# A three-stage vision tower on one core: the selective scan one period closer to its chunk, B and C spread by GpSimd, the short k-tiles in pairs

## The edit

- `out_proj` and `rows` of a chunk run two periods behind its k-tiles instead of three, and VectorE, ScalarE and TensorE get a new order within the period. Chunk 13 is finished inside the loop and belongs to the second batch, so the batches are 32, 24 and 9 tiles of rows (32, 20 and 13 before), and 11, 12 and 15 blocks (11, 10 and 17 before).
- B and C go to DRAM and back from GpSimd's queue, in four transfers of 32 partitions each; the scatters of the first batch are dealt over four periods between them.
- The 48-row k-tiles of an even chunk and of the odd one behind it are loaded to partitions 0 to 47 and 64 to 111, and multiplied one behind the other in the even period; the odd chunk starts its sum with it.
- The rows of the first 11 blocks are normalised by ScalarE instead of VectorE, and the first two blocks are transposed ahead of `project` of the last chunk.

```diff
@@ -35,7 +35,7 @@
 HW = HB * LP
 
 
-BATCH = [(0, 32), (32, 52), (52, NT)]
+BATCH = [(0, 32), (32, 56), (56, NT)]
 LAST = len(BATCH) - 1
 
 XR = 256
...
@@ -291,40 +294,15 @@
                 sp.dma_start(par[:, :], early).then_inc(s_const, 16)
 
             def load_rem(c):
-                if c >= 2:
-                    sp.wait_ge(s_ring_used, (SLOTS + 1) * (c - 1))
-                sp.dma_start(ring_rem[:, c % 2, :], x_rem[c]).then_inc(s_rem[c % 2], 16)
+                p, r = c // 2, CH * (c % 2)
+                if p >= 2:
+                    sp.wait_ge(s_ring_used, (SLOTS + 1) * (2 * (p - 2) + 1))
+                sp.dma_start(ring_rem[r:r + KR, p % 2, :], x_rem[c]).then_inc(s_rem[p % 2], 16)
 
             def load_slot(c, s):
                 if c >= 1:
                     sp.wait_ge(s_ring_used, (SLOTS + 1) * (c - 1) + s + 1)
                 sp.dma_start(ring[:, s, :], x_main[c, s]).then_inc(s_slot[s], 16)
-
-            def store_bc(k):
-                sp.wait_ge(s_bc_out, k + 1)
-                if k >= 2:
-                    sp.wait_ge(s_bin[k % 2], 32 * (k // 2))
-                    sp.wait_ge(s_cin[k % 2], 32 * (k // 2))
-                sp.dma_start(bcd[k % 2], bcs[:, :]).then_inc(s_bcw, 16)
-
-            def spread(k, kind, landed):
-
-                for half in range(2):
-                    j = (2 * half + kind) * NS
-                    src = bcd[k % 2, j:j + NS, :].rearrange("(o j) f -> o (j f)", o=1)
-                    sp.dma_start(bcr[CH * half:CH * half + CH, k % 2, kind * NS * FW:(kind + 1) * NS * FW],
-                                 src.broadcast_to([CH, NS * FW])).then_inc(landed, 16)
-
-            def spread_b(k):
-                sp.wait_ge(s_bcw, 16 * (k + 1))
-                if k >= 2:
-                    sp.wait_ge(s_dbu, k - 1)
-                spread(k, 0, s_bin[k % 2])
-
-            def spread_c(k):
-                if k >= 2:
-                    sp.wait_ge(s_hc, k - 1)
-                spread(k, 1, s_cin[k % 2])
 
             blocks = xsd.rearrange("(n t p) d -> n p t d", t=2, p=128)
 
...
@@ -361,18 +339,14 @@
                 if s == 2:
                     constants()
             load_rem(0)
+            load_rem(1)
             for c in range(PERIODS):
-                if c + 1 < G:
-                    load_rem(c + 1)
+                if c % 2 == 0 and c + 2 < G:
+                    load_rem(c + 2)
+                    load_rem(c + 3)
                 for s in range(SLOTS):
                     if c + 1 < G:
                         load_slot(c + 1, s)
-                    if s == 2 and live(c - 1):
-                        store_bc(c - 1)
-                    if s == 3 and live(c - 1):
-                        spread_b(c - 1)
-                    if s == 5 and live(c - 1):
-                        spread_c(c - 1)
                 if c == 0:
                     sp.wait_ge(s_pad_set, 1)
                     sp.dma_start(blocks[DUMMY], pad[:, :, :]).then_inc(s_pad, 16)
...
@@ -411,17 +385,25 @@
                         if c == 0:
                             pe.wait_ge(s_wt[t // SK], 16)
                         pe.wait_ge(s_slot[t // SK], 16 * (c + 1))
-                    if t == 0 and c >= 2:
+                    if t == 0 and c >= 2 and c % 2 == 0:
                         pe.wait_ge(s_h, c - 1)
+                    last = t == KT - 2 and c % 2 == 1
                     m = pe.matmul(psT[c % 2][:, :], wt[:, t, :], ring[:, t // SK, (t % SK) * CW:(t % SK + 1) * CW],
-                                  start=(t == 0), stop=False)
+                                  start=(t == 0 and c % 2 == 0), stop=last)
                     if t % SK == SK - 1:
-                        m.then_inc(s_ring_used, 1)
-                else:
+                        m.then_inc(s_ring_used, 2 if last else 1)
+                elif c % 2 == 0:
+
+                    p = c // 2
                     if c == 0:
-                        pe.wait_ge(s_wt[SLOTS], 16)
-                    pe.wait_ge(s_rem[c % 2], 16 * (c // 2 + 1))
-                    pe.matmul(psT[c % 2][:, :], wt_rem[:, :], ring_rem[:, c % 2, :], start=False, stop=True).then_inc(s_ring_used, 1)
+                        pe.wait_ge(s_wrem, 32)
+                    else:
+                        pe.wait_ge(s_h, c)
+                    pe.wait_ge(s_rem[p % 2], 32 * (p // 2 + 1))
+                    for i in range(2):
+                        r = slice(CH * i, CH * i + KR)
+                        m = pe.matmul(psT[i][:, :], wt_rem[r, :], ring_rem[r, p % 2, :], start=(i == 1), stop=(i == 0))
+                    m.then_inc(s_ring_used, 1)
 
             def setup_1():
                 pe.wait_ge(s_cen, 1)
...
@@ -527,20 +509,28 @@
                 pe.matmul(psO[:, 0:w], ones_sq, pf[:, :, 0:nt].rearrange("p e t -> p t e"), start=False, stop=True)
                 pe.matmul(psO[:, 256:256 + E], ones_sq, pf[:, :, nt], start=True, stop=True).then_inc(s_rank, 1)
 
+            def turn_rows(a):
+                if a < NXB[0]:
+                    pe.wait_ge(s_xn[0], a + 1)
+                else:
+                    pe.wait_ge(s_xn[1], a - NXB[0] + 1)
+                if a >= 2:
+                    pe.wait_ge(s_xp_out, a - 1)
+                for t in range(2):
+                    m = pe.transpose(psXi[a % 2][:, t * 128:t * 128 + 128], xnr[:, a % NN, t, :], ident)
+                m.then_inc(s_xp, 1)
+
             def expert_step(a):
-                if a < NXT:
-                    pe.wait_ge(s_xn, a + 1)
-                    if a >= 2:
-                        pe.wait_ge(s_xp_out, a - 1)
-                    for t in range(2):
-                        m = pe.transpose(psXi[a % 2][:, t * 128:t * 128 + 128], xnr[:, a % NN, t, :], ident)
-                    m.then_inc(s_xp, 1)
+                if 2 <= a < NXT:
+                    turn_rows(a)
                 if 1 <= a <= NXT:
                     b = a - 1
                     pe.wait_ge(s_w1e[b % NW], 16 * (b // NW + 1))
                     pe.wait_ge(s_xp_out, b + 1)
                     if b >= 1:
                         pe.wait_ge(s_hid, b)
+                    else:
+                        pe.wait_ge(s_vh, G)
                     for c in range(4):
                         m = pe.matmul(ps_up[:, c * XR:c * XR + XR], w1e[:, b % NW, c * 128:c * 128 + 128],
                                       xe[:, b % 2, :], start=True, stop=True)
...
@@ -576,48 +566,48 @@
                         setup_2()
                     if t == 2 and live(c - 1):
                         front(c - 1)
-                    if t == 5 and live(c - 1):
+                    if t == 4 and live(c - 1):
                         variance(c - 1)
-                    if t == 7 and live(c - 3):
-                        out_proj(c - 3)
-                    if t == 13 and live(c - 1):
+                    if t == 7 and c == ROUTE_AT + 1:
+                        ranks(0, c - 2)
+                    if t == 12 and live(c - 1):
                         project(c - 1)
-                    if t == 14 and live(c - 3):
-                        rows(c - 3)
-                    if t == 17 and c == ROUTE_AT:
-                        ranks(0, c - 2)
+                    if t == 15 and live(c - 2):
+                        out_proj(c - 2)
+                    if t == 17 and live(c - 2):
+                        rows(c - 2)
                     tok_ktile(c, t)
             front(G - 1)
             variance(G - 1)
-            out_proj(G - 3)
-            rows(G - 3)
+            ranks(1, G - 2)
+            turn_rows(0)
+            turn_rows(1)
             project(G - 1)
-            expert_step(0)
-            ranks(1, G - 2)
-            for a in range(1, 5):
-                expert_step(a)
+            expert_step(1)
+            expert_step(2)
             out_proj(G - 2)
-            expert_step(5)
+            expert_step(3)
             rows(G - 2)
-            for a in range(6, 9):
+            for a in range(4, 8):
                 expert_step(a)
             out_proj(G - 1)
+            expert_step(8)
+            rows(G - 1)
             expert_step(9)
-            rows(G - 1)
+            class_out()
             expert_step(10)
-            class_out()
+            class_row()
             expert_step(11)
-            class_row()
-            expert_step(12)
             ranks(2, G)
-            for a in range(13, NXT + 3):
+            for a in range(12, NXT + 3):
                 expert_step(a)
 
         @block.scalar
         def _(act):
             for t in range(SLOTS):
                 act.dma_start(wt[:, SK * t:SK * t + SK, :], w_main[:, SK * t:SK * t + SK, :]).then_inc(s_wt[t], 16)
-            act.dma_start(wt_rem[:, :], w_rem).then_inc(s_wt[SLOTS], 16)
+            for r in (0, CH):
+                act.dma_start(wt_rem[r:r + KR, :], w_rem).then_inc(s_wrem, 16)
             act.dma_start(par2[:, :], late).then_inc(s_const_a, 16)
 
             def log_exp_tables():
...
@@ -711,14 +701,29 @@
```

(211 more changed lines are left out.)

## The program it belongs to

```python
# tokens: h = (patches @ W.T + b, class token in front) * pos_embed; 128 x 65 x 128
h = _L0_tok_ref(x, W, b, class_token, pos_embed)
# block 1, on layernorm(h)
xy_p = swapaxes(xy @ in_proj_w.T, 1, 2)
v, hs = split(xy_p, 2, axis=1)                  # 64 + 64 features
v  = silu(dwconv_same(v, conv_v_w));  hs = silu(dwconv_same(hs, conv_hs_w))
dt, Bm, Cm = split(hs_bld @ hs_proj_w.T, [8, 16], axis=-1)
delta = softplus(dt @ dt_proj_w.T + dt_proj_b + dt_proj_b)
# scan along the tokens, per image and feature, 8 states
x_i = exp(delta_i * A) * x_{i-1} + delta_i * B_i * u_i;   y_i = sum_n(x_i * C_i)
h = h + concat([v, y + u * D]) @ out_proj_w.T
# block 2, on layernorm(h): top-1 of 6 experts, 128 -> 512 -> 128
probs = softmax(xn @ w_gating);  gate = gate1 / (gate1 + gate2 + eps)
hidden = gelu(layernorm(row) * gamma @ w1[e]);  out_row = gate * (hidden @ w2[e])
h = h + out
```

## Where the time went without the edit

| | before |
|---|---|
| time, median of 3 runs (lowest, highest) | 599.12 us (597.38, 600.16) |
| profiled execution: time, span | 597.43 us, 595.5 us |
| busy: TensorE, weight load, VectorE, ScalarE, GpSimd | 539.7, 302.8, 389.3, 253.1, 164.0 us |
| k-tiles of 128 rows (two passes each): 576 matmuls | 272.1 us busy, about 0.43 us from one pass to the next |
| 48-row k-tile: 16, two passes each | 1.12 us for the two |
| VectorE per chunk: evacuate, stats, inputs, scan | 0.75, 0.86 + 0.38, 2.33, 4.49 us |
| VectorE per chunk: times C, state sums, last sum | 2.33, 2.52, 0.49 us |
| VectorE per chunk: normalise, conv, residual | 0.76, 0.62 + 1.85, 0.75 us |
| VectorE per chunk: softplus with du | 0.27 and four of 0.43 us |
| ScalarE per chunk: SiLU, decays, copies to rows | 0.64, 3.30, 0.66 us |
| mean of one scatter, one store on GpSimd | 1.377, 0.977 us |
| TensorE's waits from 380 to 411 us | 0.84, 3.02, 1.89, 5.14, 1.89, 2.83 us |
| TensorE, 372 to 400 us and 400 to 430 us | 17.21 and 24.35 us busy, granted clock 0.76 and 0.77 |

### Its profile

One profiled execution on the slowest core, in us unless ns is written; L12 is line 12 of the kernel. 1 busy time (PEld: TensorE's weight loads), 2 busy tenths in 40 slices (PEclk: granted clock), 3 DMA queues, 4 the chain that ended last, 5 costly groups with the idle time before them and its releaser, 6 DMA issues.

```text
span 595.5 us, 7210 instructions
## 1 busy us (share of the span) xinstructions
PE 539.7 (91%) x1961; PEld 302.8 (51%) x1961; DVE 389.3 (65%) x833; ACT 253.1 (43%) x495; POOL 164.0 (28%) x145
## 2 busy tenths in 40 slices
PE   5899998999999999999999899756989897999990
PEld 2443343444434434434434344335778786888870
DVE  1122986889889879899998798979784541222220
ACT  0135533544445445345344354563434543454430
POOL 0000000000000000000027883006877477555542
PEclk9999998999999999999999899956999899899996
DMA  8968998999998999989989999687556578777620
GB/s 334 392 239 241 279 251 282 313 311 304 300 316 284 278 314 338 259 275 315 306 294 318 317 348 283 154 245 180 160 162 180 145 206 214 221 208 197 191 81 1
DMA packets 49832, 149.42 MB, mean 251 GB/s; under 512 B 7584, under 2 KB 20563, under 8 KB 45696
## 3 DMA queue, kind: packets, MB, share of 16 engines
q1 hardware_dynamic: 44208, 138.36, 76.9%
q0 software_dynamic: 4512, 8.87, 4.3%
q10 hardware_dynamic: 1072, 1.73, 0.9%
HBM read 138.55 MB, written 11.10 MB: 251 GB/s over the span
## 4 chain that ended last, share of the span: by engine, by line
PE 64%; DMA 12%; DVE 10%; issue 4%; DVEq 3%; SPq 2%; ACT 1%; ACTq 1%; POOL 1%; POOLq 0%
PE ps L416 31%; PE ps_up L545 9%; DMA ring<-x_main 8%; PE ps L557 8%; DVEq L792 3%; DMA par<-late 2%; PE ps_up L460 2%; PE ps L503 2%; PE ps_up L455 2%; PE ps L424 2%; PE ps L495 2%; DVE dB L865 2%; PE ps L536 1%; PE ps L481 1%; DVE dB L859 1%
## 5 line engine op out<-in xcount | busy, mean ns | idle before, releaser
L416 PE MATMUL ps<-ring,wt 128*128 128x512 f32 x576 | 272.1, 610 | 9.2 <-DMA ring<-x_main 9.2
L1197 POOL DMA_INDIRECT expert_scratch<-hrow,slot x65 | 89.5, 1377 | 369.5 <-DVE slot L1036 350.3
L416 PEld LDWEIGHTS ps<-ring,wt 128*128 128x128 f32 x576 | 104.7, 192 | 134.5 <-issue 119.9
L1205 POOL DMA_INDIRECT tokens_out<-ys,ring x76 | 74.3, 977 | 52.6 <-DVE ys L1104 33.6
L545 PE MATMUL ps_up<-wt,ring 128*128 128x256 f32 x304 | 78.1, 403 | 3.1 <-ACT wt L721 1.9
L1104 DVE SCALAR_TENSOR_TENSOR ys<-ps,ring 128x128 f32<-128x128 f32 x76 | 23.1, 345 | 77.9 <-PE ps L568 77.9
L911 DVE TENSOR_TENSOR_SCAN dB<-dA,dB 128x2080 f32<-128x2080 f32 x16 | 71.9, 4492 | 1.5
L557 PE MATMUL ps<-ring 128*128 128x256 f32 x304 | 72.1, 380 | 0.3 <-ACT wt L734 0.3
L687 ACT ACTIVATE dA<-delta,acol 128x256 f32<-128x256 f32 x128 | 52.8, 494 | 32.1 <-DVE delta L923 32.1
L545 PEld LDWEIGHTS ps_up<-wt,ring 128*128 128x128 f32 x304 | 58.8, 204 | 11.2 <-issue 3.1
L557 PEld LDWEIGHTS ps<-ring 128*128 128x128 f32 x304 | 58.0, 191 | 8.6 <-issue 0.6
(11 more groups left out here) (165 smaller groups left out, 501.8 us busy)
## 6 DMA issues: line engine op xcount, KB each, us to landing
ring<-x_main SPq DMA_DIRECT2D x96, 768.0 KB, 11.8
bcr<-bc_scratch SPq DMA_DIRECT2D x64, 520.0 KB, 8.9
ring<-w SPq DMA_DIRECT2D x76, 256.0 KB, 3.2
ring<-expert_scratch SPq DMA_DIRECT2D x38, 138.0 KB, 2.9
ring_rem<-x_rem SPq DMA_DIRECT2D x16, 96.0 KB, 14.5
tokens_out<-ys,ring POOLq DMA_INDIRECT x76, 3.1
wt<-w_main ACTq DMA_DIRECT2D x6, 192.0 KB, 9.3
expert_scratch<-hrow,slot POOLq DMA_INDIRECT x65, 5.0
```

Of the source, the lines that this page charges most:

```text
L416: m = pe.matmul(psT[c % 2][:, :], wt[:, t, :], ring[:, t // SK, (t % SK) * CW:(t % SK + 1) * CW], start=(t == 0), stop=False)
L1197: nc.gpsimd.indirect_dma_start(out=xsd, out_offset=bass.IndirectOffsetOnAxis(ap=slot[:, t:t + 1], axis=0), in_=hrow[:, t, :], in_offset=No ...
L1205: nc.gpsimd.indirect_dma_start(out=out.rearrange("b l d -> (b l) d"), out_offset=bass.IndirectOffsetOnAxis(ap=x[:, O_TK:O_TK + 1].bitcast( ...
```

## On the chip

Change in run time: +4.9%.

The changed kernel takes 628.36 us (median of 4 runs, 627.16 to 629.86) against 599.64 us before: a ratio of 1.0487, interval 1.0449 to 1.0526. It is 28.7 us slower, outside the range that was given.

A forecast was written before the change was run, and what follows sets the result against it. TensorE was taken to set the pace in both stages. From 599.1 us, 2 were added for the loop's net waiting and 8 taken off for handover and shorter last batch: 593, predicted as 593.5 us, range 582 to 607.

The forecast's parts named there:

- the arrival of B: In the loop, B reaches VectorE's inputs late: it must land within about 10 us of the projection while DMA engines are full.
- 2 more forecast: Loop: the net loss taken into the sum for TensorE's waits on VectorE less the pairing, 2 us.
- 8 less forecast: Handover behind the loop: 7 us for an earlier second up-projection and 1 for the shorter last batch.
- TensorE sets the pace while VectorE and the DMA engines are nearly full: Both stages paced by TensorE; in the loop it runs 23 us a period gapless, VectorE busy 19.7, DMA share 0.96.
- The pairing of the short k-tiles, 6 us: Loop on TensorE: 48-row tiles at rows 0 and 64 overlap; eight pairs save about 0.8 us each, 6 us.
- The chain on VectorE makes TensorE wait, 4 to 8 us net, of which 2 were counted: Loop: TensorE waits 1 to 1.5 us a period for VectorE; less pairing 0.3 to 0.6, for 14 periods.
- The forecast's places for SiLU: Loop period: from VectorE's start, SiLU was placed to end near 13.3 us, where TensorE wants it at 12.9.
- places good to half a microsecond only: Loop: reason given that some of the 4 to 8 us net may hide, so 2 us net was taken.
- B late as the strongest way to the other side, 21 us: Loop: late B costs 1.5 us a period, 21 us, less 8, about 612 us; chance of slower overall 0.27.
- The handover, 7 us won, and 1 for the shorter last batch: From loop to experts: second up-projection 5 to 9 us sooner, 7 taken, plus 1 for the shorter last batch.
- The two waits named, 3.02 and 1.89: Handover: two of TensorE's six waits, 15.6 us in all; these two were to go.
- the 5 to 9 us: Handover: how much sooner the second up-projection should come, first up-projections no longer standing behind the 4.5 us scan.

## Review

### Why the prediction was wrong

The kernel went from 599.64 to 628.36 us, where 593.5 was forecast. The step that failed is the arrival of B: the forecast named it, priced it at 21 us, and then put nothing for it into the sum. Of the 35 us by which the forecast missed, about 16 lie in the loop (2 more forecast, 18.3 measured), 13.5 behind it (8 less forecast, 5.5 more measured), and 5.3 at the start, which the forecast did not look at. The range ended at 607 us, below the forecast's own case of a late B, 612.

The main cause is the new order on VectorE, which puts the inputs and the scan of a chunk ahead of the next chunk's convolution. TensorE's next projection hangs on that convolution, and the inputs hang on B, which now has 11.0 us from the issue of its store on GpSimd to its use, where the old order gives 16.9. The same GpSimd transfers and the same paired k-tiles under the old order (of all three engines, with the old batches) take 590.99 us, 1 per cent under the kernel before; with the new order, 628.36. The loop alone, from first to last evacuation, takes 340.9 us with the old order and 369.4 with the new one. With the new order but B and C not transferred it takes 352.8, and with the statistics, 1.25 us of VectorE's work, also moved to the end of the period 341.1. So these two limits, B's deadline and the length of VectorE's chain, account for the whole difference of the loop.

**TensorE sets the pace while VectorE and the DMA engines are nearly full.** Right for the loop of the kernel before, and it should have been read as a warning, since every wait that the new order brings falls on the engine that sets the pace. After the change TensorE is busy 69.1 of 72 us between 180 and 252 us, where it was busy all of them.

**The pairing of the short k-tiles, 6 us.** Right in kind. Four passes on rows 0 to 47 and 64 to 111 take 1.13 us where two took 1.12, and under the old order two periods take 44.74 us against 45.84: 1.1 us for each pair, about 8 us over the loop. The Trainium skill, page TensorEngine Tiling (Array Packing), section Key Properties, says that tiles of the array work independently of one another; this trace agrees, with the 1.13 us.

**The chain on VectorE makes TensorE wait, 4 to 8 us net, of which 2 were counted.** The mechanism was right: a wait of 1.1 us before the out-projection was forecast and 0.85 to 1.09 measured in the steady periods. The forecast's places for SiLU add up to 12.9 us and not to 13.3; it ended 12.9 us behind the evacuation, and TensorE did not wait there. The sum behind it has a slip: a pair of periods saves 0.8 us by the pairing, so 1 to 1.5 us of waiting less 0.4 leaves 0.6 to 1.1 us a period, 8 to 15 us over 14 periods, and not 4 to 8. Measured, periods of 23.97 and 23.03 us average 0.58 above the 22.92 of before. Over the whole loop much of this is offset: without the transfers it took 352.8 us, 1.7 more than before, since the kernel before lost time of its own there (a period of 26.4 us, with a wait of 1.67 us for patches and a mean granted clock of 0.93, which took 24.1 without the transfers). So the 2 us of the sum came near the loop's net by luck. The reason given for them, places good to half a microsecond only, is a reason for a wider range and not for a smaller term.

**B late as the strongest way to the other side, 21 us.** This is the step that failed: it was named, and the sum holds nothing for it. It is what happened, and without the transfers the time fell by 0.035 or 21 us, but not as a steady 1.5 us a period; that the size agrees is luck. The two largest cases are the first use of B, where VectorE waited 9.0 us and the period took 32.0 us instead of 20.8, and a period with scatters. There B and C of the last projection were ready at 341.3 us, GpSimd was still at scatters until 344.8, its store landed by 349.4, VectorE waited 3.69 us for B and TensorE 4.12 for the SiLU behind it; that period took 27.9 us, 23.7 before. Leaving the transfers out brought the kernel from a ratio of 1.0487 to 1.0137. It is also hidden in the steady periods: with the statistics moved out of the chain VectorE's waiting for B rose from 16.9 to 32.7 us and nothing was won (ratio 1.0509), while the same move without transfers brought 1.0137 to 0.9899. The deadline could be had from the order in the diff before the run; the profile before gave a median of 8.9 us to landing for a half of B or C, and to it come the small store and the issue, so 11 us was no safe distance. From 85 to 325 us, SyncE's queue in the kernel before and GpSimd's in the changed one show these transfers with their median time to landing:

```profile
bcr<-bc_scratch SPq DMA_DIRECT2D x40, 520.0 KB, 9.9
bc_scratch<-bcs SPq DMA_DIRECT2D x11, 32.5 KB, 8.7
...
bcr<-bc_scratch POOLq DMA_DIRECT2D x80, 260.0 KB, 4.9
bc_scratch<-bcs POOLq DMA_DIRECT2D x10, 32.5 KB, 3.2
```

On the old queue the medians of the store and of a half add up to 18.6 us, so by this estimate it would hardly have met a deadline of 11; the new order with B and C on the old queue was not run.

**The handover, 7 us won, and 1 for the shorter last batch.** Wrong in sign: from last evacuation to last up-projection the kernel took 193.4 us before and 198.9 after. The two waits named, 3.02 and 1.89 us before out-projection and rows of chunk 13, did go. In their place came those for the mask (2.35), for the rows of the first two blocks (3.46 and 2.68) and for SiLU (1.26). The chain of waits of the changed kernel shows how they came:

```profile
408.29 2.45 DMA expert_scratch<-hrow,slot
...
414.64 2.79 DMA ring<-expert_scratch
417.61 0.24 issue
417.86 0.48 ACT wt L712
418.35 1.28 ACT L617
419.65 0.65 ACT vu L649
420.33 1.08 PE ps L462 x2
```

The last scatters of the first batch, dealt into the last period, end at 409 us; the blocks are loaded only then, and ScalarE normalises them in its queue ahead of the SiLU of the last chunk, whose convolution had ended at 415.7. With SiLU and the last projection put first, the projection came 3.9 us sooner and the rest took 194.0 us; the time, 625.06 us, has an interval too wide to confirm it. The second up-projection came 30.9 us behind the last evacuation, 31.1 before: nothing of the 5 to 9 us was won. With the two limits of the loop taken away it came 27.2 us behind it, 3.9 sooner than before, and still the whole rest took 193.4 us, as before (195.1 without the transfers alone). A later wait, 5.9 us before the ranks of the last batch where the kernel before had 1.25, adds to it; it was not tried by itself.

**The start was not looked at.** Two more remainder loads on SyncE's queue, and one more on ScalarE's ahead of the second parameter table, came into the start. TensorE waited 4.95 us for that table, not 1.96, and then ran at a lower clock (mean granted clock 0.86 from 6 to 30 us, 1.00 before, so part of it at 1.2 GHz). The first evacuation came 5.3 us later. With the table issued ahead of the remainder weights, and the two remainders behind the ring's slots, it came at 30.61 us, not 34.40 (32.95 to 34.48 in the other kernels with this start), and the time, 623.71 us, has an interval that still overlaps that of the changed kernel.

### What to carry to other kernels

When a pipeline is made a stage shorter, write down for each transfer the time from its producer to its consumer before and after, and compare it with the slowest landing of the profile, not the median. A wait at the head of an in-order queue is paid by everything behind it, on other engines too. A risk that is named and priced belongs in the sum or at least in the range. If a term of a sum is worked out from rows, let it stand and put its doubt into the range. And when removing one limit wins nothing, look for a second one of the same length under it before the first is called harmless: here 1.25 us off VectorE's chain brought 0.024 of the time only after the transfers were gone.

### What the runs showed of the hardware

GpSimd's scatters (indirect stores of rows, 0.96 us at the median) stretch beside VectorE's long operations on two operands in SBUF. Timelines of GpSimd and of VectorE in the changed kernel:

```profile
358.30 2.34 POOL L1205 DMA_INDIRECT expert_scratch<-hrow,slot  x1 [0.30 <-issue]
360.94 4.22 POOL L1205 DMA_INDIRECT expert_scratch<-hrow,slot  x1 [0.30 <-issue]
365.46 0.96 POOL L1205 DMA_INDIRECT expert_scratch<-hrow,slot  x1 [0.30 <-issue]
366.73 0.96 POOL L1205 DMA_INDIRECT expert_scratch<-hrow,slot  x1 [0.30 <-issue]
```

```profile
357.48 2.33 DVE L865 TENSOR_TENSOR dB<-du,bcr 128x2080 f32<-128x2080 f32 x1 [3.69 <-DMA bcr<-bc_scratch]
359.90 4.49 DVE L923 TENSOR_TENSOR_SCAN dB<-dA,dB 128x2080 f32<-128x2080 f32 x1
364.31 0.73 DVE L892 TENSOR_TENSOR vh<-ps_up,rs 128x256 f32<-128x256 f32 x2
365.13 0.66 DVE L903 TENSOR_SCALAR cv<-vh,par 128x260 f32<-128x260 f32 x2
365.86 1.85 DVE L907 SCALAR_TENSOR_TENSOR cv<-vh,par,cv 128x260 f32<-128x260 f32 x4
```

The scatter of 4.22 us starts in the scan and ends 0.8 us behind it. The next ones, beside the convolution, take 0.96 us, though its operations, of about 0.5 us each, also take two operands from SBUF. The plain transfers of B and C from the same queue were not stretched. In the changed kernel they took 0.532 to 0.642 us each, but there few of them stand beside long operations; with the old order many stand beside the scan or a product of two SBUF operands, and they took 0.537 to 0.609 us. The Trainium skill, page SBUF — State Buffer, section SBUF: two separate sides, says that VectorE and GpSimd share a pair of ports as an exclusive lock, which an operation of VectorE with two SBUF inputs holds only against a GpSimd operation that reads SBUF. The trace agrees for the long operations: the scatter, whose rows and row numbers lie in SBUF, was held up (4.22 us), the transfers from DRAM were not (at most 0.642 us). Beside the short operations of the convolution it shows no delay (0.96 us).

An order that left VectorE idle 2 to 3 us at the end of each period cost TensorE 1 us in the middle of it. VectorE's busy time from 180 to 252 us, 59.2 of 72 us (62.1 before), does not show that TensorE waits for it.
